# Cross-attention layer on one core: stack copies in pairs, a new order of loads and first steps, and unread identity matmuls

### Which function is being tuned?

```python
x = layer_norm(hidden_states, ln1_w, ln1_b)
q = x @ q_w + q_b; k = ctx @ k_w + k_b; v = ctx @ v_w + v_b      # 16 heads
scores = jnp.where(mask, einsum('bhqd,bhkd->bhqk', q, k) / 4, finfo.min)
out = softmax(scores) @ v
hidden = out @ cproj_w + cproj_b + hidden_states
y = layer_norm(hidden, ln2_w, ln2_b)
return hidden + gelu(y @ fc_w + fc_b) @ proj_w + proj_b
```

### Which lines change?

- k and q parts lie in one tensor `parts`, both stacks in one `stack_kq` with k beside q for each head. `stack_parts` issues one DMA per slot, which takes a k part and the q part that belongs to it, and writes rows n, n+6, ... n+90 of the stack (16 partitions). It waits for both parts. The mask row is issued ahead of them. The maxima of a tile are transposed by two matmuls into 16 rows, and stacked as 2 rows of 8 runs.
- fc_w is loaded by SyncE ahead of group 0's copies, cproj_w and its bias behind them, proj_w and its bias behind group 1's. The mask rows on VectorE have 512 elements for 256 and stand ahead of group 0's rests.
- k, q and v of group 2 are made in `second_step`, not in the first `full_step`; group 1's k and q go to banks 4 and 5. The sums for fc's bias stand behind group 1's q in one piece, those for cproj's bias behind the second score. proj_lo is made by GpSimd at the end of `second_step`, not by VectorE in the first `full_step`.
- `keep_clock(out, n)` issues n matmuls of the bf16 identity with itself into a bank that is free then: 48, 4, 12, 14, 14, 10, 20, 14 in the first two steps, and 24 in the first full step. Nothing reads them.

```diff
-        part = {(n, k): [sb(f"part_{n}{k}{s}", [P, KC, GT], BF16) for s in range(2)]
+        parts = [sb(f"parts{s}", [P, 2 * PARTS, TT, KC, P], BF16) for s in range(2)]
+        part = {(n, k): [parts[s][:, PARTS * "kq".index(n) + k, :, :, :] for s in range(2)]
                 for n in "qk" for k in range(PARTS)}
-        rest = {n: sb(f"rest_{n}", [P, KC, GT]) for n in "qk"}
-        q_stack = [sb(f"q_stack{s}", [P, H, GT], BF16) for s in range(2)]
-        k_stack = [sb(f"k_stack{s}", [P, H, GT], BF16) for s in range(2)]
+        rest = {n: sb(f"rest_{n}", [P, TT, KC, P]) for n in "qk"}
+        stack_kq = [sb(f"stack_kq{s}", [P, H // KC, 2, TT, KC, P], BF16) for s in range(2)]
+        k_stack = [stack_kq[s][:, :, 0, :, :, :] for s in range(2)]
+        q_stack = [stack_kq[s][:, :, 1, :, :, :] for s in range(2)]
 
...
+            def stack_parts(g):
+
+                for k in range(PARTS):
+                    sp.wait_ge((k_lead, k_second, k_third)[k], g.count(1, 1))
+                    sp.wait_ge((q_lead, q_second, q_third)[k], g.count(1, 1))
+                    for n in range(SLOTS):
+
+                        if max(K_SLOTS[n], Q_SLOTS[n]) == k:
+                            k_at, q_at = K_SLOTS[n], PARTS + Q_SLOTS[n]
+                            sp.dma_start(stack_kq[g.slot][n:MASK_ROW:SLOTS]
+                                         .rearrange("r h s t m w -> r (h s) (t m w)"),
+                                         parts[g.slot][:, k_at:q_at + 1:q_at - k_at]
+                                         .rearrange("p s t m w -> p s (t m w)")) \
+                              .then_inc(stacked[g.slot], 16)
 
             def first_step(a):
                 load_ctx(Group(0, 2))
-                stack_k(a, (0,))
-                stack_q(a, (0,))
-                for k in (1, 2):
-                    stack_k(a, (k,))
-                    stack_q(a, (k,))
-                sp.wait_ge(stacks_set[0], 32)
+                load_w("fc", fc_raw, fc_w)
                 sp.wait_ge(mask_ready, 1)
+                sp.wait_ge(stacks_set[0], 16)
                 stack_mask(a)
+                stack_parts(a)
+                load_w("c", w_raw["c"], cproj_w)
+                load_row(cb_rows, cproj_b, cb_loaded)
...
             def second_step(a, b):
-                sp.wait_ge(stacks_set[1], 32)
+                sp.wait_ge(stacks_set[1], 16)
                 stack_mask(a)
-                stack_k(a, (0,))
-                stack_q(a, (0,))
-                for k in (1, 2):
-                    stack_k(a, (k,))
-                    stack_q(a, (k,))
-                load_row(pb_rows, proj_b)
+                stack_parts(a)
+                load_w("proj", proj_raw, proj_w)
+                load_row(pb_rows, proj_b, pb_loaded)
 
...
-                pool.wait_ge(bias_ready, 2)
+                pool.wait_ge(bias_ready, 3)
                 x_and_bias(b)
-                x_and_bias(a)
+                third_k(Group(0, 2))
+                third_q(Group(0, 2))
                 rest_of_o(b, 0)
                 rest_of_o(b, 1)
                 row_scale(b, 0)
                 row_scale(b, 1)
+                x_and_bias(a)
+                pool.wait_ge(w_high["proj"], 1)
+                gp.tensor_tensor(proj_lo[:], proj_raw[:], proj_hi[:].bitcast(F32),
+                                 ALU.subtract).then_inc(w_split["proj"], 1)
 
             def full_step(a, b, c, ahead=True):
-                third_k(a)
-                third_q(a)
+                if not first_full(c):
+                    third_k(a)
+                    third_q(a)
...
-                act.dma_start(fc_raw[:], fc_w.rearrange("(k p) n -> p k n", p=P)).then_inc(w_loaded["fc"], 16)
...
+                lead_k(Group(0, 2))
                 exp(b, 0)
+                lead_q(Group(0, 2))
                 exp(b, 1)
+                second_k(Group(0, 2))
+                second_q(Group(0, 2))
                 o_lead(b, 0)
-                o_lead(b, 1)
                 keep_maxima(a, 0)
                 stack_maxima(a, 0)
+                o_lead(b, 1)
+                act.wait_ge(w_loaded["proj"], 16)
+                high(proj_hi, proj_raw, w_high["proj"])
...
+                dve.wait_ge(mask_loaded, 16)
+                ve.tensor_scalar(mask_rows[:], mask_u8[:].rearrange("g (t w) -> g t w", t=TT).unsqueeze(2)
+                                 .broadcast_to([G, TT, KC, P]), 1.0, -MASKED, ALU.subtract,
+                                 ALU.mult).then_inc(mask_ready, 1)
...
+                normal1(Group(0, 2))
+                dve.wait_ge(bias_summed, 2)
+                ve.tensor_tensor(fc_bias[:], bank7[:, 1, 0, 0:MB], col[:, COLS["fc_b"]:COLS["fc_b"] + MB],
+                                 ALU.add).then_inc(bias_ready, 1)
                 maxima(b, 0)
-                dve.wait_ge(bias_summed, 2)
-                dve.wait_ge(rows_loaded, 16)
-                ve.tensor_tensor(c_bias[:], bank5[:, 0, :], cb_rows[:], ALU.add).then_inc(bias_ready, 1)
                 maxima(b, 1)
                 rest_of_z(Group(0, 2))
+                dve.wait_ge(bias_summed, 3)
+                dve.wait_ge(cb_loaded, 16)
+                ve.tensor_tensor(c_bias[:], bank7[:, 0, :, :].rearrange("p k t -> p (k t)"), cb_rows[:],
+                                 ALU.add).then_inc(bias_ready, 1)
                 rest_of_scaled("fc", fc_lo, fc_raw, fc_hi, "ln2_w")
+                left_k(Group(0, 2))
+                left_q(Group(0, 2))
                 outputs(b, 0)
+                maxima(a, 0)
                 outputs(b, 1)
-                maxima(a, 0)
...
+                for m in range(KC):
+                    last = mm(n_t_ps[:, P * m:P * m + P], n_parts[p][:, m, :, :].rearrange("p k h -> p (k h)"), ident_b[:],
+                              start=(m == 0), stop=True, skip_group_check=True)
+                last.then_inc(n_turned, 1)
...
+            def keep_clock(out_ap, n):
+
+                for _ in range(n):
+                    mm(out_ap, ident_b[:], ident_b[:], start=True, stop=True, skip_group_check=True)
+
             def first_step(a):
+                pe.wait_ge(idents_ready, 2)
+                keep_clock(scores[:, 0, 0:P], 48)
+                turn_z(a)
+                keep_clock(scores[:, 0, 0:P], 4)
+                pe.wait_ge(w_split["k"], 1)
+                make_k(a)
                 pe.wait_ge(col_loaded, 16)
                 pe.wait_ge(w_loaded["q"], 16)
                 column_sums(bank7[:, 0, 0, 0:KC], w_raw["q"], "ln1_b", range(KC)).then_inc(bias_summed, 1)
-                pe.wait_ge(idents_ready, 2)
-                turn_z(a)
-                pe.wait_ge(w_split["k"], 1)
-                make_k(a)
...
             def second_step(a, b):
 
                 turn_z(a)
                 make_k(a)
                 make_q(a)
+                pe.wait_ge(w_loaded["fc"], 16)
+                pe.wait_ge(bias_ready, 1)
+                column_sums(bank7[:, 1, 0, 0:MB], fc_raw, "ln2_b", range(MB)).then_inc(bias_summed, 1)
                 make_v(a, 0)
                 make_v(a, 1)
-                pe.wait_ge(stacks_set[0], 32)
+                keep_clock(scores[:, 0, 0:P], 12)
+                pe.wait_ge(stacks_set[0], 16)
                 first_score(b)
+                turn_z(Group(0, 2))
+                make_k(Group(0, 2))
+                pe.wait_ge(k_left, 2)
+                turn_maxima(b, 0)
+                score(b, 1)
                 pe.wait_ge(w_loaded["c"], 16)
                 pe.wait_ge(vb_repeated, 1)
+                pe.wait_ge(bias_ready, 2)
                 for k in range(KC):
-                    last = mm(bank5[:, 0, :], vb_rep[:, k, :], w_raw["c"][:, k, :], start=(k == 0),
-                              stop=(k == KC - 1), skip_group_check=True)
+                    last = mm(bank7[:, 0, :, :].rearrange("p k t -> p (k t)"), vb_rep[:, k, :], w_raw["c"][:, k, :],
+                              start=(k == 0), stop=(k == KC - 1), skip_group_check=True)
                 last.then_inc(bias_summed, 1)
-                turn_maxima(b, 0)
-                score(b, 1)
-                make_k(Group(0, 2))
-                turn_z(Group(0, 2))
+                pe.wait_ge(q_left, 2)
+                keep_clock(bank5[:, 0, 0:P], 14)
                 turn_maxima(b, 1)
-                pe.wait_ge(w_loaded["fc"], 16)
-                pe.wait_ge(bias_ready, 2)
-                share_of_fc_bias(range(0, MB // 2))
+                keep_clock(bank5[:, 0, 0:P], 14)
+                make_q(Group(0, 2))
                 shift(b, 0)
-                share_of_fc_bias(range(MB // 2, MB)).then_inc(bias_summed, 1)
                 shift(b, 1)
                 pe.wait_ge(v_kept, 1)
                 pe.wait_ge(ones_ready, 2)
+                pe.wait_ge(bias_ready, 3)
                 weigh(b, 0)
-                pe.wait_ge(stacks_set[1], 32)
+                pe.wait_ge(stacks_set[1], 16)
                 first_score(a)
+                keep_clock(bank5[:, 0, 0:P], 10)
```

(19 more changed lines are left out.)

211 lines of the change are left out of this document (91 added, 120 removed).

### What did one profiled run look like?

One profiled execution on the slowest core, in us unless ns is written; L12 is line 12 of the kernel. 1 busy time (PEld: TensorE's weight loads), 2 busy tenths in 40 slices (PEclk: granted clock), 3 DMA queues, 4 the chain that ended last, 5 costly groups with the idle time before them and its releaser, 6 DMA issues.

```text
span 258.7 us, 7970 instructions
## 1 busy us (share of the span) xinstructions
PE 216.3 (84%) x3324; PEld 200.9 (78%) x3324; DVE 173.4 (67%) x377; ACT 123.8 (48%) x269; POOL 86.9 (34%) x100
## 2 busy tenths in 40 slices
PE   0974089759979999999699995999999988699795
PEld 0974069649968988989599895989998987599695
DVE  2683046495799768977687593767896669349661
ACT  3568203128922785378305960278338813541050
POOL 5345121113842085128410751128414511212300
PEclk9998559776999999999979996799999999779999
DMA  6999992006900395049801892059406930100011
GB/s 204 292 208 225 186 160 90 4 8 114 125 7 4 109 179 86 5 136 141 98 3 50 172 127 27 5 159 151 62 4 121 130 44 3 44 0 3 3 41 41
DMA packets 24255, 23.10 MB, mean 89 GB/s; under 512 B 2908, under 2 KB 23964, under 8 KB 24220
## 3 DMA queue, kind: packets, MB, share of 16 engines
q1 hardware_dynamic: 21616, 19.75, 43.7%
q10 hardware_dynamic: 2604, 2.85, 4.5%
HBM read 7.62 MB, written 2.10 MB: 38 GB/s over the span
## 4 chain that ended last, share of the span: by engine, by line
PE 41%; DVE 19%; DMA 15%; SPq 13%; issue 8%; ACT 3%; POOL 1%; ACTq 0%; POOLq 0%; DVEq 0%
PE bank L1049 11%; SPq L341 10%; PE bank L1051 8%; PE bank L1050 8%; DMA k_stack<-part_k 8%; DMA k_stack<-mask_rows 5%; PE bank L1123 4%; DVE mx L813 4%; DVE recip L859 3%; PE scores L1079 3%; DVE g_hi L876 2%; PE bank L1194 2%; DMA col<-in_cols 2%; DVE st L831 1%; PE bank L1066 1%
## 5 line engine op out<-in xcount | busy, mean ns | idle before, releaser
L859 DVE RECIPROCAL recip<-bank 128x256 f32<-128x256 f32 x16 | 28.1, 1754 | 21.3 <-PE bank L1123 21.3
L1049 PE MATMUL bank<-proj_hi,g_hi 128*128 128x256 f32 x128 | 39.0, 304 | 3.7 <-DVE g_lo L878 3.6
L1049 PE MATMUL bank<-z_hi,fc_hi 128*128 128x256 f32 x128 | 38.8, 303 | 2.2 <-DVE z_lo L924 2.2
L1051 PE MATMUL bank<-proj_lo,g_hi 128*128 128x256 f32 x128 | 36.8, 287 | 0.0
L1050 PE MATMUL bank<-proj_hi,g_lo 128*128 128x256 f32 x128 | 36.8, 287 | 0.0
L1051 PE MATMUL bank<-z_lo,fc_hi 128*128 128x256 f32 x128 | 36.4, 284 | 0.0
L1050 PE MATMUL bank<-z_hi,fc_lo 128*128 128x256 f32 x128 | 36.3, 284 | 0.0
L813 DVE TENSOR_REDUCE mx<-scores 128x16 f32<-128x1024 f32 x16 | 19.5, 1221 | 24.4 <-PE scores L1079 24.4
L563 POOL TENSOR_TENSOR o_lo<-o,o_hi 128x256 fp32r<-128x256 f32 x16 | 18.3, 1142 | 46.4 <-ACT o_hi L611 46.4
L549 POOL TENSOR_TENSOR rs<-ve,power 128x1 f32<-128x1 f32 x16 | 9.8, 614 | 62.3 <-DVE ve L839 62.3
L618 ACT ACTIVATE fc_raw<-bank,fc_bias 128x256 f32<-128x256 f32 x64 | 26.5, 468 | 6.4 <-PE bank L1051 6.2
(11 more groups left out here) (121 smaller groups left out, 586.0 us busy)
## 6 DMA issues: line engine op xcount, KB each, us to landing
k_stack<-part_k SPq DMA_DIRECT2D x48, 128.0 KB, 5.0
q_stack<-part_q SPq DMA_DIRECT2D x48, 128.0 KB, 5.8
x_in<-in_x SPq DMA_DIRECT2D x8, 256.0 KB, 3.4
ctx_in<-in_ctx_t SPq DMA_DIRECT2D x7, 256.0 KB, 4.3
out<-y SPq DMA_DIRECT2D x7, 256.0 KB, 2.2
fc_raw<-in_fc_w ACTq DMA_DIRECT2D x1, 1024.0 KB, 10.4
proj_raw<-in_proj_w ACTq DMA_DIRECT2D x1, 1024.0 KB, 15.8
ctx_in<-in_ctx_t ACTq DMA_DIRECT2D x1, 256.0 KB, 4.0
```

Of the source, the lines that this page charges most:

```text
L859: ve.reciprocal(recip[:], bank7[:, 1, :, :]).then_inc(recip_made, 1)
L1049: mm(out_ap, a_hi, b_hi, start=first, stop=False, skip_group_check=True)
L1051: return mm(out_ap, a_hi, b_lo, start=False, stop=last, skip_group_check=True)
```

### What were the times without the change?

| | us |
|---|---|
| median of 3 executions | 260.54 (257.79 to 260.97) |
| profiled execution, its own time | 260.51 |
| its span, first to last instruction | 258.7 |
| TensorE busy | 216.3 (84%) |
| VectorE busy | 173.4 (67%) |
| ScalarE busy | 123.8 (48%) |
| GpSimd busy | 86.9 (34%) |
| mean granted clock of TensorE | 0.921 of 2.4 GHz |

### Did it help?

Change in run time: -7.6%.

The changed kernel takes 240.19 us (median of 4 executions, 238.54 to 242.11) against 260.71 (257.79 to 260.97) for the kernel before on the same chip: a ratio of 0.924, with a 95% interval of 0.914 to 0.934. The forecast was 238.5 in a range of 231 to 249.5. The profiled execution took 240.4, its span 238.4, with a mean granted clock of 0.979 (0.921 before); the spans of all four lie between 236.7 and 240.3.

A forecast was written before the change was run, and what follows sets the result against it. Clean steps were taken as bound by TensorE (24.6 to 25.0 us), long ones as held by late stack copies. 260.5 - 11.3 (head) - 2.1 - 3.7 - 4.9 - 1.0 + 0.8 = 238.3, said as 238.5; range 231 to 249.5.

The forecast's parts named there:

- The steps: Steps behind the first fc: copy waits, low clock and proj_lo on VectorE go, gaining 2.1, 3.7, 4.9 and 1.0 us.
- proj_lo off VectorE: First step: moving this subtraction to GpSimd takes 2.3 us off VectorE, gain 2.1 us (27.07 to 25.0).
- The added matmul for the maxima: Transposed maxima take two matmuls; the added one at 0.07 us, twelve behind the head, loses 0.8 us.
- The copies' rate: Stack copies to spread rows: some 200 GB/s, between 113 and 306; 1.5 MB takes 8 us against 14.
- The head: Start to first fc: first score at 28.7 us for 33.55, first fc at 53.3 for 64.59, gain 11.3 us.
- the 2.0 us for a low clock: Head, up to the first score: 2.0 us added to TensorE's 26.7, since the clock may fall in gaps.
- mask rows of 2.1 us: Head: VectorE's mask instruction, with twice the elements, taken at 2.1 us, ends the q rest at about 17.3.
- From first score to first fc: Second part of the head: 24.6 us for 31.0; VectorE's chain summed to 24.9, TensorE's list to 24.6.
- B: Rival: copies stay at 113 GB/s, halved issues don't help, steps 3, 4 and 6 keep waits; 249.5 us; chance 0.13.
- C: Rival: fillers don't hold the clock (245 us) or cost their upper price, 0.23 us each (253 us); chance 0.10.
- D: Rival, better: VectorE's mask costs 1.1 us, no clock falls, first fc at 49 to 50; 234 us; chance 0.11.
- E: Rival, slower: strided copies take d longer to land, steps from the second on wait; 259 + 5d us; chance 0.04.

### Why was the prediction right, step by step?

The sign, the mechanism of the steps and the size were right: 240.2 for 238.5. The closeness of the total is partly luck: of the three parts of the sum, the first score and the steps came out 1.5 and 1.3 us better than taken, and the stretch between them 4.5 worse, and the errors cancelled.

**The steps.** Forecast 11.7 less 0.8, so 10.9; measured 12.2. The third and fourth step lost their copy waits and their low clock with them, as the chain of the earlier trace rows and the windows of the earlier trace rows had shown: 24.70 for 28.55 and 25.05 for 29.67, against a forecast of 24.8 for both. proj_lo off VectorE gave 2.5 for the 2.1 taken. The added matmul for the maxima, taken at 0.8 us in all, can't be seen in steps of 24.65 to 24.70. The copies' rate, the term with no row in the trace before, was taken as some 200 GB/s between 113 and 306; it is 211. The rule on ports quoted in the prediction (the Trainium skill, "SBUF — State Buffer", Door 1: The DMA port swizzle) gives about 109 GB/s for 16 neighbouring rows; the traces agree, with 113 and 100. The factor of about two for rows six apart is the prediction's own working from the rows on each port, and 211 against 113 is 1.9; single copies got 280, more than that. That ports are the reason, and not something else about neighbouring rows, no run isolates. The prediction tied the gain to the halved issues as well; with twelve single copies to spread rows the steps are the same, so the issues were no part of it.

**The head.** Forecast 11.3, measured 8.3; this is the step that failed. Up to the first score it was 1.5 better than forecast: TensorE's own queue was last, not the copies, as said, and part of the 2.0 us for a low clock was needed (the fc sums are followed by v, fillers and score at a clock of 0.57 from 24 to 28; with 1.00 there, in the kernel with fc_w late, the score came 1.2 us earlier). One term was right for a wrong reason: mask rows of 2.1 us were 0.41, and a wait for ctx took their place. The row of 1.06 us for half the elements had a GpSimd instruction beside it (the third part of k, 16.00 to 17.16), so it was a poor price for the instruction alone.

From first score to first fc the forecast had 24.6 us, from VectorE's chain, and it took 29.1. The step at fault is that sum: it priced VectorE's instructions by rows taken where GpSimd was quiet, gave the n_t copy no term and no row, and gave TensorE no stalls. Measured in their place: fc_lo 3.48 for 2.47, z 1.37 for 0.41, both beside a GpSimd subtraction or sum; n_t 6.15 us in the queue with proj_w; TensorE's stop until 43.15. The experiments show that these stand behind each other: with the copy wait gone the stall is last, and with late copies of ones the same. In none of the traces did the first fc come before 56.24. The traces are of single executions, though, and the shortest execution of the change has a span 1.7 us below the profiled one. What would bring the first fc forward stays open.

**The rivals.** B (113 GB/s stays, 249.5) fell with the rate. C was half wrong. Its price of a filler was wrong: 0.06 each at 2.4 GHz (20 in 1.28), 0.12 at 1.2 GHz (12 from 25.77 to 27.20), far under 0.23. Its cost of a clock not held, 6.7, measured 1.8 to 2.5. The page "TensorE: Matmul & The Clock Gate" (Part 1) of the Trainium skill puts the ramp penalty at under 1% of a typical span; 1.8 to 2.5 of 241 us is 0.7 to 1.0%, so the size agrees, though here the fillers at the start gave nothing and the later ones all of it. D (234) needed first fc under 50.5; its time was also some 1 us too low, since the mask (1.0) and the clock (2.0) together bring 53.3 only to 50.3. E fell: in no step of the change did a stack copy come late. But the kernel with pairs into neighbouring rows shows how much dearer copies can do: it is 10% slower than before.

**The half not seen.** The prediction treated the redesign as one whole. Taken apart, a destination written with a step of six is two thirds of it by medians (13.3 of 20.5 us) and three quarters by the profiled spans (15.1 of 20.3); pairs, order, loads and proj_lo together are 5.3 or 2.7, fillers 1.9 or 2.5.

### What carries over to other kernels?

When DMA engines show a full share at a low rate, look at how many partitions the copy reaches at once, and spread its rows over all of them before reordering anything. Pairing copies to save issues showed no gain here, and gave the DMA engines a lower rate in both forms. Fillers at the very start gave nothing; later ones, ahead of a long stretch that TensorE bounds, gave about 1% at most. A small copy that is waited for lands sooner with nothing large issued ahead of it, but look for what ends next before counting on the gain. And when the executions of one kernel differ by several us, one trace of each doesn't settle a difference of 1 or 2.

### What did the runs show that was not expected?

- To neighbouring rows the same bytes in the same 1 KB runs go at 113 GB/s in single copies and at 100 in pairs. The kernel with those pairs is 10% slower than before, not merely as slow.
- An 8 KB copy behind a 1 MB load took 5 to 7 us, 11.4 in the kernel with neighbouring rows, and under 3 with no such load ahead of it.
- Copies that write three rows of ones held back another load by almost 3 us, in the kernel with fc_w late at a mean share of the DMA engines of 0.36. A low mean share does not say that a load is free to land.
- A stop of TensorE of 1.8 to 3.3 us (in the kernel with neighbouring rows one of 6.3, up to 67.89) that no semaphore explains. In seven kernels it ends at 43.0 to 43.4, and everywhere 1.3 to 1.7 us behind a 16 KB packet on the queue q8. Where a row says "issue", look at the instruction queues in the list of DMA queues before calling a stop unexplained.
